# A vision transformer's attention stage: four 64x64 tiles in place of full-array matmuls on block-diagonal copies

## What was changed

k, v and their low parts are kept once, without zero blocks: one instruction writes each of k_hi, k_lo, v_hi and v_lo, and the memsets of the copies go. The two images of a pair of images now stand in the two halves of the partitions of scores, logits and exponentials, and the two heads in the two halves of the columns. Scores, logits, denominators and weighing run as matmuls on 64x64 tiles, in two phases: in one the tiles on the diagonal, in the other those beside it. The first phases stand between the projections of Q, the second ones after them. ScalarE writes the rounded exponential to SBUF first, then the unrounded one back into the logits' PSUM bank, where VectorE reads it to form the low part. ScalarE does exponential, inverse and v_hi at the head of a slot, VectorE forms prob_lo before it treats K, and GpSimd takes k_lo before q_lo. Lines of PE functions that the diff takes out and that are printed above are left out here, and indents are cut.

```diff
+k_hi = sb("k_hi", [128, PAIRS, T], F16, own)
+k_lo = sb("k_lo", [128, PAIRS, T], F16, own)
+v_hi = [sb(f"v_hi{i}", [128, GI // 2, PAIRS * D], F16, own) for i in range(2)]
+v_lo = [sb(f"v_lo{i}", [128, GI // 2, PAIRS * D], F16, own) for i in range(2)]
...
+def halves(phase):
+    for i in range(GI // 2):
+        for e in range(2):
+            yield i, e, e ^ phase
+def rows(part, width=TAB):
+    return slice(TAB * part, TAB * part + width)
+def image(b):
+    return slice(b * N, b * N + N)
+def keyed(i, h):
+    return slice((h * GI // 2 + i) * N, (h * GI // 2 + i) * N + N)
...
+    def project(g, j, odd, side, swapped):
+        n = PAIRS * g + j
+        if j == 0 and side == K and swapped == 0 and not (known(g) and g == 0):
             pe.wait_ge(x_lo_done, g)
...
+        if side == Q:
+            pe.wait_ge(term_done[swapped], n + 1)
+        elif not (known(g) and n == 0):
+            pe.wait_ge(term_done[2 + swapped], n)
+        at = ((1 - side) * PAIRS + j) * D
+        hi, lo = wqk_hi[:, swapped, at:at + D], wqk_lo[:, swapped, at:at + D]
+        to = images(psum[:, BANK_QK[swapped], :], WIDE)
+        pe.matmul(to, hi, x_hi[odd][:, :, 0:WIDE], start=True, stop=False)
+        pe.matmul(to, hi, x_lo[odd][:, :, 0:WIDE], start=False, stop=False)
+        if side == Q and swapped == 0 and exists(before(g, j, 3)):
+            weigh_inputs(*before(g, j, 3))
+        if side == Q and swapped == 1:
+            halves_done(g, j)
+            if exists(before(g, j, 1)):
+                scores_inputs(*before(g, j, 1))
+        pe.matmul(to, lo, x_hi[odd][:, :, 0:WIDE], start=False, stop=True).then_inc(proj_done, 1)
     def values(g, p, odd):
...
         pe.matmul(to, lo, wv_hi[:, :], start=False, stop=False)
         pe.matmul(to, hi, wv_lo[:, :], start=False, stop=True).then_inc(values_done, 1)
-    def scores(g, j):
-        n = PAIRS * g + j
-        pe.wait_ge(qk_hi_done, 3 * n + 3)
+    def scores_inputs(g, j):
+        n = PAIRS * g + j
+        pe.wait_ge(qk_hi_done, 2 * n + 2)
         pe.wait_ge(v_lo_done, min(n + 3, V_ITEMS) if known(g) else n + 3)
...
+    def scores(g, j, phase):
+        for i, e, h in halves(phase):
+            b = 2 * i + e
+            mm = pe.matmul(psum[rows(e, N), BANK_SCORES, keyed(i, h)], q_hi[rows(h), j, image(b)],
+                           k_hi[rows(h), j, image(b)], start=True, stop=True)
+        mm.then_inc((scores_half, scores_done)[phase], 1)
+    def maxima(g, j):
+        n = PAIRS * g + j
+        pe.wait_ge(low_k_done, n + 1)
+        pe.wait_ge(low_q_done, n + 1)
         pe.wait_ge(neg_done, n + 1)
-        pe.wait_ge(low_k_done, 2 * n + 2)
-        pe.wait_ge(low_q_done, n + 1)
         if not (known(g) and n == 0):
-            pe.wait_ge(prob_done, 2 * n)
+            pe.wait_ge(prob_lo_done, n)
         pe.matmul(psum[:, LG, 0:T], heads_r[:, :], neg_max[:, j % 2, :], start=True, stop=False)
...
+    def logits(g, j, phase):
+        n = PAIRS * g + j
+        for i, e, h in halves(phase):
+            b = 2 * i + e
+            to = psum[rows(e, N), LG, keyed(i, h)]
+            pe.matmul(to, k_hi[rows(h), j, image(b)], q_hi[rows(h), j, image(b)], start=False, stop=False)
+            pe.matmul(to, k_hi[rows(h), j, image(b)], q_lo[rows(h), j, image(b)], start=False, stop=False)
+            mm = pe.matmul(to, k_lo[rows(h), j, image(b)], q_hi[rows(h), j, image(b)], start=False,
+                           stop=(phase == 1 and i == GI // 2 - 1))
+        mm.then_inc((logits_half, logits_done)[phase], 1)
+    def weigh_inputs(g, j):
         n = PAIRS * g + j
         pe.wait_ge(prob_lo_done, n + 1)
-        if not (known(g) and n == 0):
-            pe.wait_ge(log_den_done, n)
-        pe.matmul(psum[:, DEN, 0:T], headrows[:, :], prob_hi[:, j % 2, :], start=True, stop=False)
-        pe.matmul(psum[:, DEN, 0:T], headrows[:, :], prob_lo[:, j % 2, :], start=False, stop=True).then_inc(den_done, 1)
         if j == 0:
             pe.wait_ge(v_lo_done, GI // 2 * (g + 1))
         if not (known(g) and n == 0):
+            pe.wait_ge(log_den_done, n)
             pe.wait_ge(heads_done, n)
...
+    def weigh(g, j, odd, phase):
+        n = PAIRS * g + j
+        half = GI // 2 * N
+        for e in range(2):
+            h = e ^ phase
+            for part, p in enumerate((prob_hi, prob_lo)):
+                mm = pe.matmul(psum[rows(h), DEN, e * half:e * half + half], headrows[rows(e, N), rows(e)],
+                               p[rows(e, N), j % 2, h * half:h * half + half], start=(part == 0), stop=(part == 1))
+        if phase == 1:
+            mm.then_inc(den_done, 1)
+        for i, e, h in halves(phase):
+            to = psum[rows(h), OUT, (e * GI // 2 + i) * N:(e * GI // 2 + i) * N + N]
+            values_of = slice(j * D + HD * h, j * D + HD * h + HD)
+            pe.matmul(to, v_hi[odd][rows(e, N), i, values_of], prob_hi[rows(e, N), j % 2, keyed(i, h)], start=True, stop=False)
+            pe.matmul(to, v_hi[odd][rows(e, N), i, values_of], prob_lo[rows(e, N), j % 2, keyed(i, h)], start=False, stop=False)
+            mm = pe.matmul(to, v_lo[odd][rows(e, N), i, values_of], prob_hi[rows(e, N), j % 2, keyed(i, h)], start=False, stop=True)
+        mm.then_inc((weigh_half, pv_done)[phase], 1)
...
+    def halves_done(g, j):
+        if exists(before(g, j, 2)):
+            pe.wait_ge(logits_half, PAIRS * g + j - 1)
+        if exists(before(g, j, 3)):
+            pe.wait_ge(weigh_half, PAIRS * g + j - 2)
     def slot(g, j, odd):
         out_proj = j == 3 and exists(g - 1) and not (known(g) and g > LAST)
+        first, second, third = before(g, j, 1), before(g, j, 2), before(g, j, 3)
+        odd3 = odd if j >= 3 else 1 - odd
         if exists(g):
-            project(g, j, odd, K)
+            project(g, j, odd, K, 0)
+            project(g, j, odd, K, 1)
         if out_proj:
             project_out(g - 1, 0)
         if exists(g) and exists(v_item(g, j, odd)):
             values(*v_item(g, j, odd))
         if out_proj:
             project_out(g - 1, 1)
-        if exists(before(g, j, 2)):
-            logits(*before(g, j, 2))
+        if j == 1 and exists(g - 3):
+            spread(g - 3, 1)
+        if exists(second):
+            maxima(*second)
+            logits(*second, 0)
         if out_proj:
             project_out(g - 1, 2)
         if exists(g):
...
+            project(g, j, odd, Q, 0)
+        else:
+            if exists(third):
+                weigh_inputs(*third)
+            pe.ldweights(headrows[:, :], tile_position=(0, 0))
+        if exists(third):
+            weigh(*third, odd3, 0)
+        if exists(g):
+            project(g, j, odd, Q, 1)
+        else:
+            halves_done(g, j)
+            if exists(first):
+                scores_inputs(*first)
+            pe.ldweights(headrows[:, :], tile_position=(0, 0))
+        if exists(first):
+            scores(*first, 0)
+        if exists(second):
+            logits(*second, 1)
+        if exists(third):
+            weigh(*third, odd3, 1)
+        if exists(first):
+            pe.wait_ge(scores_half, PAIRS * g + j)
+            pe.ldweights(headrows[:, :], tile_position=(0, 0))
+            scores(*first, 1)
         if out_proj:
...
         act.wait_ge(rope_done, 2 * n + 1)
         if not (known(g) and g == 0):
             act.wait_ge(logits_done, n - PAIRS + 1)
-        for h in range(2):
-            rows = slice(TAB * h, TAB * h + TAB)
-            nc.scalar.activation(k_hi[rows, j, :, TAB * h:TAB * h + N],
-                                 images(k_sum[rows, j % 2, :]), ACT.Copy).then_inc(qk_hi_done, 1)
+        nc.scalar.activation(k_hi[:, j, :], k_sum[:, j % 2, :], ACT.Copy).then_inc(qk_hi_done, 1)
     def high_values(g, p, odd):
         act.wait_ge(values_done, GI // 2 * g + p + 1)
         if not (known(g) and g < 2):
             act.wait_ge(pv_done, PAIRS * (g - 1))
-        for b in range(2):
-            for h in range(2):
-                src = psum[TAB * b:TAB * b + N, BANK_V, :].rearrange("p (j h d) -> p j h d", j=PAIRS, h=2)
-                nc.scalar.activation(v_hi[odd][TAB * h:TAB * h + N, 2 * p + b, :, HD * h:HD * h + HD],
-                                     src[:, :, h, :], ACT.Copy).then_inc(v_hi_done, 1)
+        nc.scalar.activation(v_hi[odd][:, p, :], psum[:, BANK_V, :], ACT.Copy).then_inc(v_hi_done, 1)
     def exponent(g, j):
         n = PAIRS * g + j
         act.wait_ge(logits_done, n + 1)
-        if not (known(g) and n < 2):
-            act.wait_ge(prob_lo_done, n - 1)
-        nc.scalar.activation(prob[:, j % 2, :], psum[:, LG, 0:T], ACT.Exp, scale=HD ** -0.5).then_inc(prob_done, 1)
         if not (known(g) and n < 2):
             act.wait_ge(pv_done, n - 1)
         nc.scalar.activation(prob_hi[:, j % 2, :], psum[:, LG, 0:T], ACT.Exp, scale=HD ** -0.5).then_inc(prob_done, 1)
+        act.wait_ge(prob_done, 2 * n + 1)
```

(68 more changed lines are left out.)

32 lines of the change are left out of this document (removed).

## The computation

```python
def _L0_attn_ref(x, gamma, w_qkv, w_out):      # x: (64, 49, 128)
    xn = rms_norm(x, gamma)
    q, k, v = heads_of(xn @ w_qkv)             # 8 heads of 64
    q = apply_rope(q); k = apply_rope(k)
    attn = jnp.einsum('bhnd,bhmd->bhnm', q, k) * d ** -0.5
    attn = jax.nn.softmax(attn, axis=-1)
    out = jnp.einsum('bhnm,bhmd->bhnd', attn, v)
    return transpose_heads(out) @ w_out

h = _L0_tok_ref(x, ...)                        # patches: convolution, layer norm, dense
h = h + _L0_attn_ref(_layernorm(h), ...)
h = h + _L0_ffn_ref(_layernorm(h), ...)        # top 2 of 8 experts, gelu
```

## Where the time went without the edit

| what | value |
|---|---|
| median of 3 runs | 679.21 us (676.88 to 681.55) |
| the profiled execution's span | 675.4 us |
| TensorE matmul busy | 607.7 us, 90% |
| VectorE busy | 538.3 us, 80% |
| GpSimd busy | 498.2 us, 74% |
| ScalarE busy | 486.0 us, 72% |

### Its profile

One profiled execution on the slowest core, in us unless ns is written; L12 is line 12 of the kernel. 1 busy time (PEld: TensorE's weight loads), 2 busy tenths in 40 slices (PEclk: granted clock), 3 DMA queues, 4 the chain that ended last, 5 costly groups with the idle time before them and its releaser, 6 DMA issues. The chain is left out here.

```text
span 675.4 us, 14545 instructions
## 1 busy us (share of the span) xinstructions
PE 607.7 (90%) x4358; PEld 467.3 (69%) x4390; DVE 538.3 (80%) x882; ACT 486.0 (72%) x820; POOL 498.2 (74%) x471
## 2 busy tenths in 40 slices
PE   2599966899889898998987899999999999999997
PEld 1255535777777777777755678787878878787885
DVE  4332225798888888888866999999999999999996
ACT  0055654677767777677756688888888888888895
POOL 6231113998778787787833789898989999898996
PEclk9699986999999999999997999999999999999999
DMA  8877800000000000000003000000000000000000
GB/s 200 227 195 209 218 22 1 1 2 2 1 2 2 1 1 0 0 0 1 3 2 124 0 2 13 0 13 1 12 0 0 12 0 12 0 12 0 12 1 12
DMA packets 9219, 22.29 MB, mean 33 GB/s; under 512 B 1276, under 2 KB 2428, under 8 KB 9180
## 3 DMA queue, kind: packets, MB, share of 16 engines
q1 hardware_dynamic: 7776, 18.80, 10.2%
q10 hardware_dynamic: 1404, 2.98, 1.8%
HBM read 20.17 MB, written 1.61 MB: 32 GB/s over the span
## 5 line engine op out<-in xcount | busy, mean ns | idle before, releaser
L1275 POOL TENSOR_TENSOR hidden<-act_out 128x392 f32<-128x392 f32 x256 | 276.1, 1096 | 49.6 <-ACT act_out L1233 43.7
L1233 ACT ACTIVATE act_out<-scaled,vec 128x784 f32<-128x784 f32 x256 | 237.7, 946 | 47.6 <-POOL hidden L1275 24.0
L1170 DVE TENSOR_TENSOR scaled<-psum,scales 128x784 f32<-128x784 f32 x256 | 243.6, 969 | 14.8 <-PE psum L1106 9.3
L1125 PE MATMUL psum<-hidden,w_sb 128*128 128x392 f32 x384 | 157.0, 491 | 0.0
L1104 PE MATMUL psum<-f_hi,w_hi 128*128 (+1 forms) x256 | 144.4, 564 | 2.8 <-DVE f_lo L1161 2.2
L1106 PE MATMUL psum<-f_hi,w_lo 128*128 (+1 forms) x256 | 87.8, 343 | 0.0
L1105 PE MATMUL psum<-f_lo,w_hi 128*128 (+1 forms) x256 | 87.6, 342 | 0.0
L884 DVE TENSOR_TENSOR term<-psum,const 128x392 f32<-128x392 f32 x128 | 68.1, 563 | 19.8 <-PE psum L601 18.6
L1125 PEld LDWEIGHTS psum<-hidden,w_sb 128*128 128x128 f32 x384 | 70.3, 188 | 0.8
L1104 PEld LDWEIGHTS psum<-f_hi,w_hi 128*128 128x128 f32 x256 | 48.9, 191 | 30.0 <-DVE f_lo L1161 2.3
L1105 PEld LDWEIGHTS psum<-f_lo,w_hi 128*128 128x128 f32 x256 | 49.1, 192 | 25.8
(11 more groups left out here) (157 smaller groups left out, 1220.8 us busy)
## 6 DMA issues: line engine op xcount, KB each, us to landing
patch<-in_patches SPq DMA_DIRECT2D x28, 367.5 KB, 4.3
shifts<-in_shifted_w SPq DMA_DIRECT2D x4, 600.0 KB, 12.8
scales<-in_w SPq DMA_DIRECT2D x8, 256.0 KB, 4.7
w_sb<-in_w SPq DMA_DIRECT2D x8, 256.0 KB, 5.6
out<-result SPq DMA_DIRECT2D x8, 196.0 KB, 1.9
patch<-in_patches ACTq DMA_DIRECT2D x4, 367.5 KB, 13.3
scales<-in_w_qkv ACTq DMA_DIRECT2D x1, 768.0 KB, 24.8
const<-in_consts ACTq DMA_DIRECT2D x1, 329.5 KB, 21.4
```

The source lines that it names most:

```text
L1125: pe.matmul(to, w2_sb[:, c, :], hidden[:, c % HIDDEN, :], start=(c == 0), stop=False).then_inc(down_done, 1)
L1170: nc.vector.tensor_tensor(scaled[:, c % DEPTH, :].rearrange("p (i t) -> p i t", i=2), psum[:, c % DEPTH, 0:T].unsqueeze(1).broadcast_to([1 ...
L1233: nc.scalar.activation(act_out[:, c % DEPTH, :], scaled[:, c % DEPTH, :], ACT.Gelu, bias=vec[:, V_B1 + c:V_B1 + c + 1]).then_inc(gelu_done, 1)
L1275: nc.gpsimd.tensor_tensor(hidden[:, c % HIDDEN, :], act_out[:, c % DEPTH, 0:T], act_out[:, c % DEPTH, T:2 * T], ALU.add).then_inc(hidden_d ...
```

## Forecast, written ahead of the run

TensorE alone was to set the attention slot: 6.7 + 0.86 + 0.2 = 7.8 us against 7.4, 13 us slower over 32 slots, less 4 to 6 us at the pipeline's ends: 687 us, range 660 to 706.

## Measured

The edit cost 4.4% of the run time.

The changed kernel takes 708.5 us (median of 4 runs, 704.1 to 711.4) where the kernel before takes 678.6 us: the ratio is 1.0445, with a 95% interval of 1.0392 to 1.0497. It is slower by 30 us.

The account below looks back on a forecast made before the run.

Parts of the forecast that it names:

- VectorE and GpSimd would fall to about 5.1 us per slot and release the scores: Attention slot: fewer subtractions cut VectorE from 6.5 and GpSimd from 5.9 us; TensorE's 0.7 us idle, mostly before scores, goes.
- TensorE would get more work: Attention slot: logits and weighing go from 24 to 48 small matmuls each, lengthening TensorE's 6.7 us to 7.8 us.
- larger term: Logits and weighing: 48 small matmuls take 1.05 us where 24 took 0.62, 0.43 us more, twice, 0.86 per slot.
- The way to the other side that the prediction named: Repeats on a small tile overlap like tile changes: 48 matmuls 0.67 us, slot 7.0, kernel 663 us; faster by over 1%: 0.35.
- The smaller term: Attention slot: denominators, two in a row per tile, and three more full-to-quarter tile changes cost 0.2 us together.
- the sum of 1.06 us: TensorE's added work per attention slot: 0.86 us for logits and weighing plus 0.2 for denominators and tile changes.
- With remaining waits hidden: Attention slot: TensorE alone sets its 7.8 us; waits still left add nothing.
- The clock was taken as full: Attention stage: the granted clock is full in the profile before; no loss to the clock entered the slot's 7.8 us.
- The gain of 4 to 6 us where the pipeline fills and empties: Pipeline's start and end: shorter chains give back 4 to 6 us of the 13 us lost over 32 slots.

## Review

### Why the prediction was right in direction and wrong in size

The change made the kernel 30 us slower, 708.5 us against 678.6; forecast were 687, with a range of 660 to 706. The main cause, 25 of the 30 us, is the order of ScalarE's work, which the change altered beside the tiles: it put v_hi, which has to wait for the values matmul, ahead of the router's small operations. TensorE then waited 9.8 us for a copy of the router's scales and 5.2 us for v_lo, behind a late norm, and its clock fell to half behind several of these waits. With the scale copy, the square and the norm back ahead of v_hi, and nothing else touched, the kernel took 683.8 us, within 1% of the kernel before.

The prediction's points, one by one:

- That VectorE and GpSimd would fall to about 5.1 us per slot and release the scores was right: they measured 5.1 and 4.8 us (56.6 and 52.7 us busy in 100 us with 11 slots), and TensorE's wait for v_lo fell from 19.0 to 5.2 us. What this relief is worth shows where nothing else gets worse: with ScalarE's order mended and full-array logits, denominators and weighing on the new copies the kernel took 664.7 us, 14 us less than before. That kernel mixes products of two heads or images, so it is a measure and no way out; and the 14 us are net, for its scores still run on small tiles in two visits and its other orders are the new ones.
- That TensorE would get more work was right. The sum had 0.86 us per slot for 48 small matmuls in place of 24, in logits and in weighing, and 0.2 for denominators and changes of tile. Measured is 0.85 us per slot in a slot without waits (8.61 against 7.76 us), and 22 us of busy time at full clock over the stage, where the sum had 34. Its larger term was the wrong one: a repeat on the same small tile was taken to cost 26 ns, 1.05 us for 48. The trace shows the two tiles of a phase side by side: a pair every 31 ns in weighing and every 27 in the logits, 0.74 and 0.65 us for 48, so 0.15 us more instead of 0.86. The way to the other side that the prediction named, an overlap at 14 ns a matmul, was nearly right as a pace and wrong as an outcome. The smaller term was too small: it has to hold the other 0.7 us. From start to start a step between small tiles and the full array takes 0.28 us where the same step without a change takes 0.19, and the step back 0.12 where it takes 0.03; at about 0.09 us, the six changes more per slot are, as an estimate, 0.5 us. The denominators and about 0.1 us that isn't assigned are the rest. That the sum of 1.06 us came near the measured 0.85 is luck, since its two terms erred in opposite directions. The Trainium skill, on its page "TensorEngine Tiling (Array Packing)", section "Key Properties", says that a change of tiling mode drains the engine. The trace agrees in kind, by those 0.09 us: with full-array logits and weighing, which halves the changes from 8 to 4, the slot was 0.41 us shorter, of which part is the pace of the small matmuls. Halving the changes by moving the small matmuls together cost 7 us more (690.8 against 683.8), since waits of 6.0 and 5.5 us took the place of 7.6 us of work.
- "With remaining waits hidden" is the step that failed, a term put at nothing. The prediction took the waits of before, saw that their cause went, and let TensorE alone set the slot. It didn't read the new order of ScalarE for waits that it would make. The waits for the scale copy and for v_lo came to 15.0 us, and the idle time of the stage hardly fell, 31.6 to 28.0 us; with the three operations moved back it was 15.9.
- The clock was taken as full, as the rows of before showed it. 22.0 us of the stage were lost to the lower clock, where before 5.1 were. With the waits taken away by ScalarE's order 6.8 were left. With full-array logits, denominators and weighing and the waits in place 17.0 were lost, so it isn't the small tiles of these that bring the clock down. Waits alone don't explain it all either: the kernel before had some of up to 1.7 us in mid-stage with the clock staying full.
- The gain of 4 to 6 us where the pipeline fills and empties wasn't tested alone.

Worked out from the profiles of the stage, its growth of 35.5 us is 22.2 us of work and 16.9 lost to the clock, less 3.6 of idle time. As the runs take it apart: ScalarE's order is worth 25 us (708.5 to 683.8), the small tiles 19 us (683.8 to 664.7; about 11 of them work, the rest clock and a standstill of 3.7 us at the loop's turn), and the change without both gains 14 us (678.6 to 664.7). The three belong together by construction, 25 + 19 - 14 = 30.

### What to carry to other kernels

When a change reorders an engine that isn't the bottleneck, follow each of its small operations to the one that waits for it: an operation that must wait for this slot's matmul shouldn't stand ahead of ones whose inputs are ready and whose PSUM bank the bottleneck wants back. Saving copies on relieved engines is worth only as much as the bottleneck's own work stays the same; here the cheaper copies, without the tiles that they require, would have gained about 14 us, and those tiles took 19. A wait of the matmul engine can cost twice, once as a wait and again through its clock: here removing the waits gave back 12 us of idle time and 15 of clock.

### What the runs showed of the hardware

- In the changed kernel the clock of TensorE fell from 2.4 to 1.2 GHz within 1 us behind two of five waits of 1.97 us, and 2 to 3 us behind three of seven waits of 0.6 to 0.8 us. With the scale copy moved ahead of v_hi it fell behind four of the seven waits of that kind. In the kernel before, waits of up to 1.7 us between 120 and 350 us were never followed by a fall. What tells them apart stays open.
- From start to start, a step from full-array to 64x64 matmuls took 0.28 us and the step back 0.12, where the same steps between full-array matmuls took 0.19 and 0.03.
- The gap at the loop's turn, with all engines idle, was there in every kernel with 6086 matmuls (3.2 to 3.7 us, 6 kernels) and in none with 4358 (3 kernels). The instruction queue moved 45 packets in each of the former and 23 or 24 in the latter. That the longer loop body has to be fetched again is an inference; no run changed the body's length alone.
- Full-array matmuls of 49 columns started every 26 ns, pairs of 64x64 ones every 27 ns (logits) to 31 ns (weighing). The Trainium skill, on its page "TensorEngine Tiling (Array Packing)", section "Instruction Overhead", gives about 60 cycles for each matmul however few its columns. At 2.4 GHz that is, as an estimate, 25 ns, and the trace agrees for the full array. On two tiles one such interval passed for each pair.
